# 8-wide attention of a macaron network: one projection per batch row, three score banks, maxima inside q

**Profile.** One profiled execution on the slowest core, in us unless ns is written; L12 is line 12 of the kernel. 1 busy time (PEld: TensorE's weight loads), 2 busy tenths in 40 slices (PEclk: granted clock), 3 DMA queues, 4 the chain that ended last, 5 costly groups with the idle time before them and its releaser, 6 DMA issues. The chain is left out here.

```text
span 1456.1 us, 21387 instructions
## 1 busy us (share of the span) xinstructions
PE 1113.2 (76%) x5946; PEld 725.3 (50%) x5946; DVE 867.5 (60%) x2113; ACT 602.8 (41%) x1448; POOL 557.8 (38%) x567
## 2 busy tenths in 40 slices
PE   3899279999997599664586378999999997455691
PEld 3676234444443567443465255555555554245471
DVE  5443757777774634369634756656656563587445
ACT  1233126666665033221032427756757566220132
POOL 3577411111110277544275513332323321264374
PEclk9999569999999589875588589999999999675696
DMA  5112200000000311350112212222222221310122
GB/s 173 37 54 52 65 15 22 16 14 22 14 14 11 137 51 52 95 203 0 33 48 67 80 46 71 75 64 72 74 57 76 70 64 32 124 81 4 53 53 70
DMA packets 74538, 85.94 MB, mean 59 GB/s; under 512 B 12112, under 2 KB 54864, under 8 KB 74192
## 3 DMA queue, kind: packets, MB, share of 16 engines
q1 hardware_dynamic: 66512, 68.60, 15.8%
q0 software_dynamic: 7936, 16.27, 4.4%
HBM read 42.09 MB, written 13.37 MB: 38 GB/s over the span
## 5 line engine op out<-in xcount | busy, mean ns | idle before, releaser
L1015 DVE TENSOR_REDUCE a_tops<-ps 128x2 fp32r<-128x1024 f32 x128 | 153.4, 1222 | 45.0 <-PE ps L858 43.1
L976 ACT ACTIVATE a_probs<-ps 128x512 f32<-128x512 f32 x256 | 138.9, 595 | 52.9 <-PE ps L866 48.8
L1462 ACT ACTIVATE a_main_turned<-ps 128x384 f32<-128x384 f32 (+1 forms) x192 | 94.1, 525 | 116.1 <-PE ps L1357 66.8
L1451 ACT ACTIVATE a_main_probs<-ps,a_main_neg_top 128x512 f32<-128x512 f32 (+3 forms) x256 | 131.1, 531 | 22.0 <-DVE a_main_neg_top L1507 22.0
L1507 DVE CUSTOM_DVE_ANT_0 ps<-ps,a_main_mask_row 128x512 f32<-128x512 f32 (+3 forms) x256 | 119.3, 517 | 22.6 <-PE ps L1341 21.8
L1341 PE MATMUL ps<-a_main_k,a_main_q 64*128 64x128 f32 (+3 forms) x512 | 97.9, 481 | 37.0 <-ACT a_main_probs L1451 31.3
L866 PE MATMUL ps<-a_q_all,a_k_one 128*128 128x512 f32 x256 | 102.7, 461 | 3.3 <-ACT a_probs L976 2.2
L858 PE MATMUL ps<-a_k_one,a_q_all 128*128 128x512 f32 x256 | 96.7, 462 | 6.5 <-DMA a_k_one<-a_k_all 3.4
L1357 PE MATMUL ps<-ident,a_main_probs 128*128 128x128 f32 x640 | 96.0, 281 | 3.8 <-ACT a_main_turned L1462 2.2
L1357 PEld LDWEIGHTS ps<-ident,a_main_probs 128*128 128x128 f32 x640 | 70.4, 141 | 46.4 <-ACT a_main_turned L1462 35.4
L1289 POOL TENSOR_TENSOR a_main_k<-a_main_k,a_main_swapped 128x512 f32<-128x512 f32 x32 | 40.6, 1268 | 130.5 <-DMA a_main_swapped<-a_main_part 130.5
(11 more groups left out here) (369 smaller groups left out, 2665.8 us busy)
## 6 DMA issues: line engine op xcount, KB each, us to landing
a_main_swapped<-a_main_part SPq DMA_DIRECT2D x256, 64.0 KB, 2.0
r_w<-in_L_W SPq DMA_DIRECT2D x16, 512.0 KB, 8.3
a_main_v_now<-a_v_all SPq DMA_DIRECT2D x32, 256.0 KB, 2.7
r_bias<-in_L_b SPq DMA_DIRECT2D x2, 2560.0 KB, 16.6
f0a_w<-in_L_W SPq DMA_DIRECT2D x8, 512.0 KB, 6.6
a_k_one<-a_k_all SPq DMA_DIRECT2D x64, 64.0 KB, 2.0
f0b_w<-in_L_W SPq DMA_DIRECT2D x8, 512.0 KB, 7.2
f0a_exp_back<-f0a_back SPq DMA_DIRECT2D x8, 256.0 KB, 5.0
```

What stands on the lines that cost most here:

```text
L976: act.activation(probs[:, gi % 2, kc, hh, :], PSC[kc % 2], ACT.Exp, scale=HD8 ** -0.5).then_inc(exped, 1)
L1015: dve.tensor_reduce(tops[:, k % 2, 2 * half:2 * half + 2, ROWS * hh], PTOP[half], AX.X, ALU.max, negate=True).then_inc(top_read, 1)
L1451: last = act.activation(probs[:, k % 2, hh, row:row + keys], PS[bank][:, hh, at:at + keys], ACT.Exp, scale=-1.0, bias=neg_top[:, k % 2, qc ...
L1462: act.activation(turned[:, turned_at(k, hh), row:row + size], PT[(7 * k + n) % 2][:, 0:size], ACT.Copy).then_inc(t_copied, 1)
```

**Starting point.**

| what | us |
|---|---|
| median of three runs | 1458.83 |
| the profiled execution, its time / its span | 1457.85 / 1456.1 |
| TensorE / VectorE / ScalarE / GpSimd busy in the whole span | 1113.2 / 867.5 / 602.8 / 557.8 |
| norm and turn ahead of the block's main part | 161.7 to 184.9 |
| main part, up to the first instruction of the next block | 184.9 to 470.1 |
| first and last top maximum (L1015, 128 of 1.222 each) | 196.8 to 447.2 |
| first and last exponential (L976, 256 of 0.595 each) | 212.8 to 461.6 |
| first score matmul of TensorE (L866) | 209.6 |
| L845 projections, TensorE | 32 matmuls of 512 columns |

**Task.**

```python
x = x + _L0_attn_ref(_layernorm(x), Wq, Wk, Wv)

def _L0_attn_ref(x, Wq, Wk, Wv):          # B=4, S=512, D=128, 16 heads of 8
    q = (x @ Wq.T).reshape(B, S, N_HEADS, HEAD_DIM)
    k = (x @ Wk.T).reshape(B, S, N_HEADS, HEAD_DIM)
    v = (x @ Wv.T).reshape(B, S, N_HEADS, HEAD_DIM)
    q = _rope(q)      # x * cos + neg_half * sin: one factor per batch row and feature
    k = _rope(k)
    ...
    scores = jnp.einsum('bhqd,bhkd->bhqk', q, k) / np.sqrt(HEAD_DIM)
    weights = jax.nn.softmax(scores, axis=-1)
    out = jnp.einsum('bhqk,bhkd->bhqd', weights, v)
    return out.transpose(0, 2, 1, 3).reshape(B, S, D)
```

**Change tried.**

- q and k of a batch row are projected once each, for all 16 heads (8 projections instead of 32), all ahead of the first group. ScalarE writes the rotated projection as fp32 and as fp32r; the remainder is taken by GpSimd (by VectorE for the first row). The result is kept in `limbs`.
- 15 small DMAs per group place three limb products (high-high, high-low, low-high) on 96 of the 128 contraction rows of `q_all` and `k_one`; before, 4 DMAs spread k alone. From the second batch row on they are issued when the exponentials of the same group of the row before are done.
- Tops run on 96 rows. The other 32 rows hold ones in `k_one`, set once, and the negative maxima in `q_all`: ScalarE copies them there from PSUM, instead of the VectorE add.
- Scores and the maxima's rows share a ring of three banks; the fourth is the bank of the sums, into which the outputs are also turned.
- Tops of a group are made half a group earlier, rows in the middle of the group before; sums with v come two key chunks at a time in steps 1 and 3 of 8; outputs are copied and divided one group later instead of two.
- `k_one` is cleared by ScalarE in `norm_turn`, no longer by a GpSimd memset; `v_one` is cleared by GpSimd in the main part. The expanded weights and their memsets are gone.

Of the diff, added and unchanged lines of the core are shown; the calls for the first row and the last group are left out.

```diff
@@ -354,6 +354,8 @@
+                if each_scalar is not None:
+                    each_scalar(act, g)
...
+        w_qk = st.sb("w_qk", [P, 2, D])
         rope_sb = st.sb("rope", [P, B + 1])
+        rotated = st.sb("rotated", [P, 2, BANK])
+        limbs = st.sb("limbs", [P, B, 2, 2, BANK], F32R)
...
+        RING = [ps[:, 4 + k, :] for k in range(3)]
+        PO = ps[:, 7, :]
+        def clear(act, g):
+            act.activation(k_one[:, g, :, :].rearrange("p h n -> p (h n)").rearrange("p (a n) -> p a n", n=P),
+                           ident[:].unsqueeze(1).to_broadcast([P, PER * BANK // P, P]), ACT.Copy, scale=0.0)
+        one_row = limbs[0:1, B - 1, :, :, :]
...
+        norm_turn(core, name + "_ln", x, xt, w_v=wv, v=v, on_vector=set_constants,
+                  each_scalar=clear, loads=((w_qk[:, 0, :], wk), (w_qk[:, 1, :], wq), (rope_sb[:], rope)))
...
+        ITEMS = [(b, which) for b in range(B) for which in range(2)]
+        RING_AT = [("score", n) for n in range(10)] + [("rows", 0)] + [("score", n) for n in range(10, EXPS)]
+        score_at = [RING_AT.index(("score", n)) for n in range(EXPS)]
+        rows_at = RING_AT.index(("rows", 0))
+        last_in = {at % 3: at for at in range(len(RING_AT))}
         def place(b, k):
             return b + k // HGROUPS, k % HGROUPS
+        LIMBS = ((0, 0), (0, 1), (1, 0))
+        ONE_ROWS = LIMB * PARTS
+        def place_q(engine, c, b, gi):
+            engine.dma_start(q_all[LIMB * c:LIMB * (c + 1), gi, :].bitcast(F32),
+                             limbs[LIMB * gi:LIMB * (gi + 1), b, 1, LIMBS[c][1], :].bitcast(F32)).then_inc(spread[gi], 16)
+        def place_k(engine, c, b, gi, hh, placed=None):
+            at, src = LIMB * c + HD8 * hh, HD8 * (PER * gi + hh)
+            engine.dma_start(k_one[at:at + HD8, gi, hh, :].bitcast(F32),
+                             limbs[src:src + HD8, b, 0, LIMBS[c][0], :].bitcast(F32)).then_inc(placed or spread[gi], 16)
...
+            def distribute(b, gi):
+                for c in range(PARTS):
+                    place_q(sp, c, b, gi)
+                    for hh in range(PER):
+                        place_k(sp, c, b, gi, hh)
...
+            for b in range(1, B):
+                sp.wait_ge(low_done, 2 * b)
                 for gi in range(HGROUPS):
+                    sp.wait_ge(exped, EXPS * (HGROUPS * (b - 1) + gi + 1))
+                    distribute(b, gi)
...
+            for j, (b, which) in enumerate(ITEMS[2:]):
+                pool.wait_ge(high_done, 2 + j + 1)
+                pool.tensor_tensor(limbs[:, b, which, 1, :], rotated[:, j % 2, :], limbs[:, b, which, 0, :].bitcast(F32),
+                                   ALU.subtract).then_inc(low_done, 1)
...
+                pe.matmul(RING[j % 3], w_qk[:, which, :], xt[:, b * BANK:(b + 1) * BANK],
+                          start=True, stop=True).then_inc(projected, 1)
...
+            def top_scores(b, k, s, at_start=False):
+                half, hh = s % 2, s // 2
                 row, gi = place(b, k)
+                if s == 0:
+                    pe.wait_ge(spread[gi], spread_in(row, gi))
+                if not (at_start and s < 2):
+                    pe.wait_ge(top_read, 2 * PER * (HGROUPS * b + k) + s - 1)
                 for c in range(2):
                     qc = 2 * half + c
+                    last = pe.matmul(PTOP[half][:, c, :], q_all[0:LIMB * PARTS, gi, qc * P:(qc + 1) * P],
+                                     k_one[0:LIMB * PARTS, gi, hh, :], start=True, stop=True)
+                last.then_inc(top_filled, 1)
...
+            def rows(b, k, bank):
+                pe.wait_ge(top_read, 2 * PER * (HGROUPS * b + k + 1))
...
+            def scores(b, k, s, head, tail):
+                gi = k % HGROUPS
+                if s == 0:
+                    pe.wait_ge(q_ready, HGROUPS * b + k + 1)
+                for n in (2 * s, 2 * s + 1):
+                    hh, kc, at = n // GROUP, n % GROUP, score_at[n]
+                    await_bank(b, k, at, head, tail)
+                    pe.matmul(RING[at % 3], k_one[:, gi, hh, kc * P:(kc + 1) * P], q_all[:, gi, :],
                               start=True, stop=True).then_inc(scored, 1)
...
+            def group(b, k, following=2, head=False, second=False):
+                tail = following == 0
+                for s in range(2 * PER):
+                    if head:
+                        ahead = [(1 + u // 8, u % 8) for u in range(12 * s // 8, 12 * (s + 1) // 8)]
+                    else:
+                        ahead = [(1, s + PER) if s < PER else (2, s - PER)]
+                    if s == 5 and not tail and not head:
+                        await_bank(b, k, rows_at)
+                        rows(b, k + 1, RING[rows_at % 3])
+                    for more, unit in ahead:
+                        if more <= following:
+                            top_scores(b, k + more, unit)
+                    if s == 5 and head:
+                        await_bank(b, k, rows_at, head)
+                        rows(b, k + 1, RING[rows_at % 3])
+                    if s == 6 and not head:
+                        turn_out(b, k - 1)
+                    scores(b, k, s, head, tail)
+                    if s in (1, 3) and not head:
+                        for kc in (s - 1, s):
+                            sums(b, k - 1, kc, at_start=second)
+            project(0)
+            project(1)
+            pe.wait_ge(by_pool, BY_POOL)
+            for s in range(2 * PER):
+                top_scores(0, 0, s, at_start=True)
+                if s + 2 < len(ITEMS):
+                    project(s + 2)
+            pe.wait_ge(high_done, len(ITEMS) - 2)
+            rows(0, 0, RING[len(ITEMS) % 3])
+            pe.wait_ge(ones_placed, 16 * PER)
+            group(0, 0, head=True)
+            group(0, 1, second=True)
...
+            def split(j):
+                b, which = ITEMS[j]
+                src, by = RING[j % 3], rope_sb[:, b:b + 1]
+                act.wait_ge(projected, j + 1)
+                if j >= 2:
+                    if j >= 4:
+                        act.wait_ge(low_done, j - 3)
+                    act.activation(rotated[:, j % 2, :], src, ACT.Copy, scale=by)
+                act.activation(limbs[:, b, which, 0, :], src, ACT.Copy, scale=by).then_inc(high_done, 1)
+            def copy_out(b, k, at_start=False):
+                act.wait_ge(summed, HGROUPS * b + k + 1)
+                if not at_start:
+                    act.wait_ge(o_turned, HGROUPS * b + k)
                 act.activation(o_sb[:], PO, ACT.Copy).then_inc(o_copied, 1)
...
+            def take_rows(b, k, bank):
+                one = slice(ONE_ROWS, P)
+                act.wait_ge(rows_in_psum, HGROUPS * b + k + 1)
+                act.activation(q_all[one, k % HGROUPS, :], bank[one, :], ACT.Copy).then_inc(q_ready, 1)
+            def group(b, k, head=False, second=False, tail=False):
+                m = HGROUPS * b + k
+                for n in range(EXPS):
+                    if n == 10 and not head:
+                        copy_out(b, k - 1, at_start=second)
+                    if n == 10 and not tail:
+                        take_rows(b, k + 1, RING[rows_at % 3])
+                    act.wait_ge(scored, EXPS * m + n + 1)
+                    act.activation(probs[:, k % 2, n % GROUP, n // GROUP, :], RING[score_at[n] % 3], ACT.Exp,
+                                   scale=HD8 ** -0.5).then_inc(exped, 1)
...
+            def top(b, k, s):
+                half, hh = s % 2, s // 2
+                dve.wait_ge(top_filled, 2 * PER * (HGROUPS * b + k) + s + 1)
+                dve.tensor_reduce(tops[:, k % 2, 2 * half:2 * half + 2, LIMB * PARTS + HD8 * hh], PTOP[half], AX.X, ALU.max,
...
+                    if s == 5 and k == HGROUPS:
+                        dve.wait_ge(summed, HGROUPS * b + k)
+                        set_v(b + 1)
+                    if s == 6 and not head:
+                        add_out(b, k - 1)
...
```

More of the change, by code:

```diff
@@ L746, with attention8 @@
 ROWS = P // PER
-def attention8(core, name, x, wq, wk, wv, rope, row_consts):
+LIMB, PARTS = PER * HD8, 3
+def attention8(core, name, x, wq, wk, wv, rope):
     ps, ident = core.ps, core.ident
     NG = B * HGROUPS
+    EXPS = GROUP * PER
     with ExitStack() as ctx:
@@ L778, in attention8 @@
         o_n = st.sb("o_n", [P, GROUP, PER, HD8])
[L780 to L785, removed]
@@ L802, in clear @@
[L802 to L810, removed]
-        block = ctx.enter_context(core.nc.Block())
+        names = ("cleared", "ones_placed", "projected", "high_done", "first_low_done", "low_done", "top_filled", "top_read",
+                 "rows_in_psum", "q_ready", "scored", "exped", "summed", "v_set", "o_copied", "o_turned",
+                 "inverted", "scaled")
@@ new lines, in attention8, with spread_in @@
+        (cleared, ones_placed, projected, high_done, first_low_done, low_done, top_filled, top_read,
```

(230 more changed lines are left out.)

71 lines of the change are left out of this document (14 added, 57 removed).

**Outcome.** Change in run time: -2.5%.

The changed kernel takes 1422.13 us (median of four runs, 1420.69 to 1422.6) against 1458.18 us for the kernel before; the ratio is 0.975, 95% interval 0.9733 to 0.9767. It is faster by 36 us.

A forecast was written before the change was run, and what follows sets the result against it. TensorE's fixed order, waits included, was taken to set the group period. Savings of 36 (fourteen groups), 2 (last group and tail), 4 (before the groups) and 4 (prologue) sum to 46 us, so 1412 us, range 1400 to 1426.

The forecast's parts named there:

- The period: Steady group of the 8-wide attention: TensorE's fixed order sets it, falling from 16.13 to 13.5 us.
- 1.8 us for two projections: In each group, two projections of about 0.9 us each leave TensorE, saving 1.8 us.
- a wait of 1.06 us before the maxima's rows: TensorE's wait before the rows in each group shrinks, as rows come half a group after their maxima: 0.8 us saved.
- The 0.84 us before tops: TensorE's wait before a pair of tops in each group, kept at its present size.
- Fourteen groups at 2.6 us: 8-wide attention groups: 1.8 us of projections plus 0.8 us of wait saved in each, 36 us in all.
- 2 us for the last one: The last group and the tail together save about 2 us.
- The lumps: Sums with v in each group come about 1.8 us at a time, while two top banks and three score banks run dry.
- The norm: Before the groups: the 6.92 us memset goes, ScalarE's clearing of k_one costs about 1 us a turn; 4 us saved.
- The prologue: Ahead of the steady groups: a shorter split chain gains about 4 us; the first group gives little back.
- The way to a slower kernel: A group's 15 placing DMAs pass singly at 2.0 us: 30 us replace 16.13, about 1615 us; slower given 0.04.

**Why the total was nearly right and most of its terms were not.**

The forecast was 1412 us (1400 to 1426); 1422.13 was measured, inside the range, with 36 us saved where 46 were forecast.

**The main cause.** The kernel is faster because a group of the 8-wide attention takes 13.56 us instead of 16.13, and two things make that: TensorE no longer computes two projections in every group, and the scores rotate through three PSUM banks instead of two. Scores put back into two banks raised the period to 14.65 us and the kernel to 1439.4 us; two projections a group put back as well raised it to 16.37 us and 1464.4 us, past the 1458.2 us of the kernel before. So these two undo the whole gain; with both put back, the other parts of the change (earlier maxima's rows, the VectorE addition turned into a ScalarE copy, fewer split passes, lumped sums) gain nothing in sum. Whether they help once the projections are gone is not shown: the kernel before with its projections shrunk to 16 columns had a period of 15.20 us, the changed kernel with two banks 14.65, and the 0.55 us between them can all be what the shrunk projections still take (0.29 us a record pair, two of them). A third bank in the kernel before was not tried.

**The period: right size, wrong parts.** The forecast took 1.8 us for two projections and 0.8 us for a wait of 1.06 us before the maxima's rows, and came to 13.5 us, where 13.56 was measured; the third bank had no term. The term that failed is the wait. These are the rows and the sums before them in the kernel before:

```profile
303.72 1.06 PE L880 MATMUL ps<-a_probs,a_v_one 128*32 128x512 f32 x8
...
304.94 0.66 PE L900 MATMUL ps<-ident_r,a_tops 128*128 128x128 f32 x4 [0.16 <-DVE a_tops L1015]
```

The 1.06 us was idle time of the weight load, which runs ahead of the matmuls. TensorE's matmuls of the sums filled nearly all of it, and the rows found them idle for 0.16 us only. The 0.84 us before tops, which the forecast kept as a wait for VectorE, is the same: it stands before tops that follow sums, while the matmuls of the sums run. So by the trace about 0.2 us was to be had from the rows' wait (taking it away alone was not tried), and a bank that had been given nothing brought 14.65 - 13.56 = 1.09 us. That the period came out right is in good part luck: two errors cancelled.

The projections were sized rightly for the new order: put back there, in the half that TensorE fills nearly without a gap, they cost 16.37 - 14.65 = 1.72 us. In the old order cutting both to 16 columns gained 0.93 us a group (16.13 to 15.20) for 1.46 us of shorter records. One of them stood there beside VectorE's addition of the maxima to q; with it shrunk, the next score had to wait for that addition, which ended at 300.93:

```profile
300.24 0.69 DVE L1056 TENSOR_TENSOR a_q_all<-ps,a_q_all 128x512 fp32r<-128x512 f32 x1 [0.78 <-PE ps L901]
...
300.98 0.30 PEld L867 LDWEIGHTS ps<-a_q_all,a_k_one 128*128 128x128 f32 x2 [0.24 <-DVE a_q_all L1056]
```

With two banks a score matmul must wait until the exponential two places back has read its bank. An exponential takes 0.60 us, and with two banks TensorE's weight load was held 0.54 us before a score, its matmuls 0.30 us; a third bank lets it run one score further ahead. Fourteen groups at 2.6 us and 2 us for the last one were to save 38 us; from the first exponential to the last addition 35.3 us were saved, less in part since every fourth group takes 13.9 to 14.1 us.

**The lumps: not a cost.** The forecast said that sums in lumps of 1.8 us run the banks dry. The idle times are there (up to 1.90 us on ScalarE, 1.54 on VectorE after each lump), but in that half of the group TensorE is the limit, so they cost nothing. With one chunk in each of four steps ScalarE was idle for only 1.05 us after most chunks, and yet the period was 14.17 us and the kernel took 1428.0 us.

**The norm: forecast 4 us, got 1.2, and most of that is chance.** The forecast read the gain from four normalisations stretched to 9.70 us beside a memset of 6.92 us, and took 1 us a turn for ScalarE's clearing.

```profile
170.73 1.90 ACT L799 ACTIVATE a_k_one<-ident 128x2048 fp32r<-128x2048 f32 x1
170.80 1.11 DVE L231 TENSOR_SCALAR a_ln_xn<-x_res,a_ln_moments,a_ln_rstd 128x128 f32<-128x128 f32 x4 [0.47 <-POOL a_ln_rstd L282]
...
172.53 0.59 ACT L360 ACTIVATE a_xt<-ps 128x512 f32<-128x512 f32 x1
173.17 2.08 PE L347 MATMUL ps<-a_ln_w_v,a_xt 128*128 128x128 f32 x8 [2.12 <-ACT a_xt L360]
```

Without memsets beside them the four take 1.11 us. In the kernel before, GpSimd had four memsets in a row there, 1.80, 0.52, 6.92 and 0.35 us (169.96 to 179.38), of which the forecast named the longest alone; none of them stands in the norm now. VectorE won 8.6 us, but turns came 3.6 us apart on TensorE (167.37 to 170.99), and the stretch had delayed only the last of them, by 14.23 - 3 x 3.62 = 3.4 us. ScalarE's clearing of 1.90 us stands ahead of each copy of xt, so turns came 5.0 us apart (168.13 to 173.17), 1.4 us more a turn where the forecast had 1. First to last product with v took 14.23 us before and 182.35 - 168.13 = 14.22 after: the gain was given back in full. What is left of the 1.2 us is mostly the last product, 1.16 us instead of 2.08: the granted clock was 0.94 from 178 to 184.4 us, where the kernel before had 0.50 from 178 to 184.9. That is not the change's doing. The four other profiles of kernels with the same norm took 22.0, 22.9, 22.9 and 23.8 us for it (162.17 to 186.00 in the longest, at a granted clock of 0.50 in its last 8 us), against 23.2 in the kernel before. The Trainium skill ("SBUF — State Buffer", "SBUF: two separate sides") says that GpSimd and a VectorE operation in a 2-port perf mode share an exclusive pair of ports, where one blocks the other fully; the 9.70 us beside memsets against 1.11 without agrees with such blocking.

**The prologue: forecast 4 us, got 0.8.** The shorter split chain was there: the first placing DMA of split keys is issued 2.8 us into the main part (187.25), 5.2 before (190.12). But the first tops need many placing DMAs, issued one after another by three queues.

```profile
188.96 1.31 ACTq L831 DMA_DIRECT2D a_q_all<-a_limbs  x2
190.30 1.86 ACTq L837 DMA_DIRECT2D a_k_one<-a_limbs  x2
...
192.77 0.70 ACTq L837 DMA_DIRECT2D a_k_one<-a_limbs  x1
...
195.08 1.19 PE L907 MATMUL ps<-a_k_one,a_q_all 96*128 96x512 f32 x2 [6.88 <-DMA a_k_one<-a_limbs]
```

The first tops came 10.7 us into the main part (9.2 before); with two of ScalarE's DMAs moved to SyncE, 9.7. From first tops to first rows 13.9 us passed (12.7 before). Six of the eight projections now stand between the tops, the first two at 1.91 us each, when the granted clock was 0.50 (195.05 to 200.70 us), the lower of its two levels of 1.2 and 2.4 GHz; the other four took 1.02 at the higher one. That these projections are the 1.2 us is read from the order and was not tried alone. The faster way from the first rows to the first exponential made up for both, 2.6 us instead of 6.0: the first score comes 1.3 us after the rows instead of 2.8, and ScalarE has no projection to rotate before its first exponential.

**The way to a slower kernel: not taken.** One landing of 2.0 us after another would have made 30 us a group of the 15 DMAs. The queue issued them in 9.8 us, below the period of 13.56, and steady groups do not wait for them. The Trainium skill ("Trainium Kernel Development and Optimization", "Key Constraints") says that issuing from several engines saves only issue time. The trace agrees: moving two DMAs between queues gained 1 us before the first tops, and nothing in the total that could be measured (1421.1 us against 1422.1).

**What to carry to other kernels.**

When an engine computes in a fixed order for another that drains, count the banks between them before the work: here the third bank gave 1.09 us of a group, more than shrinking two projections gave in the old order (0.93). Work taken off a busy engine is worth its full time only in the stretch where that engine hardly waits (two whole projections cost 1.72 us there; 1.46 us cut from the same two in the old order gained 0.93). Idle time of the weight load is not idle time of TensorE: look at the matmul line beside it (0.16 us against 1.06). A stretched instruction is worth what it delays on the chain, not its own length (3.4 us of 8.6), and what replaces it must not stand on that chain either.

**What was not expected of the hardware.**

A change between kinds of matmul seems to cost TensorE a little each time: 8 records of sums by themselves held TensorE 1.00 us, 16 in one piece 1.86, and cutting both pieces of a group in two made it 0.61 us longer, 0.3 for each cut. Issuing one small DMA took 0.54 to 0.66 us of SyncE in steady groups, so that 15 a group fill it for 9.8 of 13.56 us, and up to 0.93 us on ScalarE's queue at the start, where three queues issued at once (two in 1.86 us).
